# Linears with H as the stationary side: whole fp32 products in place of high and low parts

## The chip, the cores and the metric

The kernel runs on the eight cores of one Trainium2 chip. Every core computes one batch row of 512 tokens with the same program and its own copy of all weights; the cores exchange nothing. The metric is the device time of the slowest core in microseconds, lower is better.

## The reference

The input `x` has 8 rows of 512 tokens with 256 features, fp32. Four residual updates follow one another; each adds to x a function of the layer norm of x:

```
x = x + attn_a(layernorm(x))      # gated linear recurrence (RG-LRU)
x = x + ffn(layernorm(x))
x = x + attn_b(layernorm(x))      # linear recurrent unit, one step
x = x + ffn(layernorm(x))         # same weights as the first ffn

attn_a: x1 = gelu(x @ Wp1.T + bp1)
        x2 = relu((x @ Wp2.T + bp2) @ conv_w.T + conv_b)
        r, i = sigmoid(x2 @ Wa.T + ba), sigmoid(x2 @ Wx.T + bx)
        a = exp(-8 softplus(-Lam) r);  h[t] = a[t] h[t-1] + sqrt(1 - a[t]^2) i[t] x2[t]
        return (x1 * h) @ Wp3.T + bp3
attn_b: y = 2 Re(C (lam * state + gamma B u)) + D u      # linear in u for a given state
ffn:    h = x;  three blocks:
          y = gelu(layernorm(linear(h, i0)) * gamma + beta);  h = linear(y, i1) + h
        linear(v, i) = v @ (dequant(q[i]) * scale + lora).T + bias
```

All weights and activations are fp32, the six feed-forward weights are integers of 4 bits with a scale for each group of 16 and a LoRA of rank 32. Before its first use each of them is made whole on the chip, and B, C and D of the recurrent unit are folded into one 256x256 matrix.

## The kernel before, in words

**Layout.** X and its norms (NRM) have tokens in the partitions, four tiles of 128 tokens, in two pairs (j = 0, 1). H, G and their parts have features in the partitions, per pair: 2 chunks of 128 features by 256 tokens. TensorE turns from the one to the other with transposes against `ident`.

**High and low parts.** Most linears multiply in three products. A value v is split into a high part (a copy into the type fp32r, L1064 on VectorE, activation with Identity on ScalarE) and a low part, the subtraction v - high (L1067 on VectorE, L931 on GpSimd). Weights have their parts in `W[:, slot, 0 or 1]`, one slot for every weight; activations in HH/HL (of H) and GH/GL (of G). high x high, high x low of the weight and low x high are added up in PSUM. Six TensorE products of 128x128 by 128x256 result for one tile and one linear. The folds of weights (L394, L595), the LoRA products (L364) and the transposes take fp32 operands as they are.

**Two forms of a linear.** With the weight stationary (`linear_features`, and `ffb` for blocks 0 and 1) the result has features in the partitions. With the activation stationary (`linear_tokens_high` L347 and `linear_tokens_low` L350) it has tokens in the partitions: the projection back `project3`, the first linear `ffa` of every block, the recurrent unit `lru`, and the last linear `ffb_tokens_end`. All but the last of these take H; `ffb_tokens_end` takes G, and `ffb_tokens_begin` adds H itself to the bank with products against an fp32r identity (`identr`, L567), one for HH and one for HL.

**Order.** Each engine has a queue written out by hand; semaphores with counts tie them. In the feed-forwards TensorE goes through blocks b and pairs j as `ffa(b, j)`, `ffb` of the pair before, `fft(b, j)` (the transposes, with bias rows L342 between them). The first linear's result goes to ScalarE (squares L802), GpSimd (rstd L942), ScalarE (norm L810), TensorE (transposes L524), ScalarE (GELU L821), VectorE and GpSimd (GH, GL), `ffb` (L546, L550), VectorE (update of H, L1406), and then ScalarE and VectorE (HH), GpSimd and VectorE (HL) and the next block's `ffa`.

**Side work.** During the attention part and the first feed-forward, VectorE, ScalarE and GpSimd also prepare weights: dequantising (`dequant`, `scale_weight` L988, `whole_weight` L1283 to L1294), high parts (`weight_high` L715) and low parts (`weight_low`, L931), and the values of the recurrent unit (`lru_chain`, many instructions of 4 to 56 elements, which `beside` puts between others; `state_chain` for `st_out`). SyncE issues all transfers.

Of the kernel before, what the change touches and what calls it, by code (L numbers as in the profile page):

```python
# [18 lines left out]
P = 128  # L19
# [51 lines left out]
W_FF0, W_LRU = 0, NLIN  # L71
W_P1, W_CONV, W_A, W_X, W_P3 = range(NLIN + 1, NLIN + 6)
NW = NLIN + 6
# [13 lines left out]
def build_program(nc):  # L87
# [18 lines left out]
    with ExitStack() as ctx:  # L106
# [78 lines left out]
        identr = sb("identr", [P, P], F32R)  # L185
# [27 lines left out]
        lru_done, lru_hi, lru_lo = sem("lru_weight_whole"), sem("lru_weight_high"), sem("lru_weight_low")  # L213
# [3 lines left out]
        n_hi_last = sem("n_high_last")  # L217
        h_copy = [sem(f"h_copied{use}") for use in range(NUSE)]
# [7 lines left out]
        p_done, p_hi, p_lo0, p_lo1 = sem("p_done"), sem("p_high"), sem("p_low0"), sem("p_low1")  # L226
# [3 lines left out]
        b_mm, h_done, h_hi0, h_hi1 = sem("ffb_mm"), sem("h_done"), sem("h_high0"), sem("h_high1")  # L230
        h_lo0, h_lo1 = sem("h_low0"), sem("h_low1")
# [91 lines left out]
        def _(pe):  # L323
# [20 lines left out]
            def linear_tokens_high(out, slot, hi, i, k, first=False):  # L344

                for wp in range(2):
                    pe.matmul(out, hi[:, k, i * P:(i + 1) * P], W[:, slot, wp, k, :], start=(first and wp == 0), stop=False)  # L347

            def linear_tokens_low(out, slot, lo, i, k, last=True):
                return pe.matmul(out, lo[:, k, i * P:(i + 1) * P], W[:, slot, 0, k, :], start=False,  # L350
                                 stop=(last and k == KC - 1))
# [16 lines left out]
            def turn_norm(r, j):  # L368

                for t in tiles(j):  # L370
# [3 lines left out]
                    elif r != LN1 and t >= TPP:  # L374
                        pe.wait_ge(n_lo, NT * r + t - TPP + 1)
                        if r == LN4:
                            pe.wait_ge(h_copy[1], t - TPP + 1)
# [95 lines left out]
            def ffa(use, b, j):  # L473

                slot = W_FF0 + 2 * b
                out = ff_banks
                ln = NT * (LN2, LN4)[use]
                if use == 0 and j == 0:
                    pe.wait_ge(wf_hi, 2 * b + 1)
                    pe.wait_ge(wf_lo, 2 * b + 1)  # L480
# [4 lines left out]
                def high_share(i, k):  # L485
                    if b:
                        pe.wait_ge((h_hi0, h_hi1)[k], nh(use, b - 1, j) + 1)
                    else:
                        if (use, j) == (1, 1):
                            pe.wait_ge(n_hi_last, i + 1)  # L490
                        else:
                            pe.wait_ge(n_hi, ln + TPP * j + i + 1)
                    linear_tokens_high(out[i], slot, HH[j], i, k)

                def low_share(i):
                    for k in range(KC):
                        if b:
                            pe.wait_ge((h_lo0, h_lo1)[k], nh(use, b - 1, j) + 1)
                        else:
                            pe.wait_ge(n_lo, ln + TPP * j + i + 1)  # L500
# [1087 lines left out]
```

## Time and profile before

| | us |
|---|---|
| median of 3 runs | 127.88 |
| lowest and highest run | 127.26, 130.27 |
| profiled execution: span of the slowest core (core 3) | 125.7 |
| spans of the eight cores | 122.2 to 125.7 |
| TensorE, share of the span busy | 87% |
| VectorE | 81% |
| ScalarE | 59% |
| GpSimd | 50% |

The span goes from the first to the last instruction of the core; the profiled execution's own time is not listed apart from it, and the runs lie 1.5 us and more above the span. A busy TensorE is one whose matmuls are in the pipeline, not one at its peak. 8.7 MB are loaded, nearly all in the first third.

### The profile page before, as it was taken

The page shows a single profiled execution, that of the slowest core. Times are in us where ns is not written, and L with a number is a line of the kernel's source. Part 1 is how long each engine was busy: PE and PEld are TensorE (multiplying, and loading weights), DVE is VectorE, ACT ScalarE, POOL GpSimd, SP SyncE. Part 2 cuts the span into 40 slices and gives each one's busy share as a digit, 9 for nine tenths or more (in the row PEclk, how much of TensorE's full clock was granted, in tenths as well). Part 3 has the DMA queues.
Part 4 walks back from the last instruction along what each step waited for, and adds up shares of the span by engine and source line. Part 5 has one row for each costly group of instructions (what it writes and reads, how often), then busy time and mean ns, then how long its engine had stood idle before and what let it go on. Part 6 is the DMA issues. An engine that isn't in the chain of part 4 may idle for free.

```text
span 125.7 us, 2154 instructions; the slowest of 8 cores (122.2 to 125.7 us)
## 1 busy us (share of the span) xinstructions
PE 109.5 (87%) x686; PEld 94.6 (75%) x686; DVE 102.4 (81%) x334; ACT 74.1 (59%) x191; POOL 63.1 (50%) x96
## 2 busy tenths in 40 slices
PE   6619999999614999996999999989989999999991
PEld 6517999987404987895677788876777888988891
DVE  1469788999999899979899988987789977787452
ACT  5002568956490238896368678541559787788720
POOL 7335643709532696597267967921335163525300
PEclk9975569999995589999999999999999999999999
DMA  2699999996000000000000000000000000000013
GB/s 13 133 354 274 160 415 372 276 325 242 0 3 0 0 0 5 0 3 0 3 0 0 5 0 0 0 0 0 0 0 8 0 0 0 8 0 0 0 58 109
DMA packets 3823, 8.69 MB, mean 69 GB/s; under 512 B 570, under 2 KB 1092, under 8 KB 3524
## 3 DMA queue, kind: packets, MB, share of 16 engines
q1 hardware_dynamic: 3812, 8.56, 22.7%
q8 instruction: 5, 0.08, 0.2%
q14 instruction: 6, 0.05, 0.2%
HBM read 8.03 MB, written 0.52 MB: 68 GB/s over the span
## 4 chain that ended last, share of the span: by engine, by line
PE 48%; DVE 26%; POOL 7%; DMA 6%; ACT 5%; issue 5%; SPq 1%; POOLq 0%; ACTq 0%
PE A L347 8%; DMA WFOLD<-w_fold 6%; PE A L350 5%; PE B L546 5%; PE XA L595 4%; PE T L524 4%; PE B L394 3%; PE B L550 3%; POOL rstd L942 3%; POOL rstd L936 2%; DVE GH L1064 2%; PE A L342 2%; PE B L610 2%; DVE GL L1067 2%; PE T L386 2%
## 5 line engine op out<-in xcount | busy, mean ns | idle before, releaser
L347 PE MATMUL A<-W,HH 128*128 128x256 f32 x120 | 20.8, 296 | 2.4 <-DVE HH L1064 2.1
L347 PEld LDWEIGHTS A<-W,HH 128*128 128x128 f32 x120 | 17.2, 198 | 3.6 <-DVE HH L1064 2.3
L942 POOL TENSOR_TENSOR rstd<-ss,mhalf 128x1 f32<-128x1 f32 x24 | 13.5, 585 | 10.6 <-ACT SQ L802 10.6
L936 POOL TENSOR_TENSOR rstd<-ve,mhalf 128x1 f32<-128x1 f32 x16 | 8.8, 576 | 18.0 <-ACT NRM L722 12.3
L350 PE MATMUL A<-W,HL 128*128 128x256 f32 x60 | 14.6, 315 | 0.1
L802 ACT ACTIVATE SQ<-A,root_eps 128x256 f32<-128x256 f32 x24 | 11.4, 476 | 3.9 <-PE A L350 3.7
L810 ACT ACTIVATE NRM<-A,rstd 128x256 f32<-128x256 f32 x24 | 11.3, 475 | 3.9 <-POOL rstd L942 3.5
L821 ACT ACTIVATE G<-T,vec,gam 128x256 f32<-128x256 f32 x24 | 12.2, 559 | 1.4 <-PE T L524 0.8
L931 POOL TENSOR_TENSOR HL<-H,HH 128x256 fp32r<-128x256 f32 x10 | 7.9, 789 | 10.2 <-ACT HH L815 7.0
L342 PE MATMUL A<-rows_s,sel 128*128 128x256 f32 x28 | 9.9, 365 | 3.5 <-ACT X L777 3.5
L350 PEld LDWEIGHTS A<-W,HL 128*128 128x128 f32 x60 | 10.3, 198 | 1.6 <-DVE HL L1067 0.4
L722 ACT ACTIVATE NRM<-X,sbias 128x256 f32<-128x256 f32 x12 | 6.0, 505 | 8.9 <-DVE sbias L1077 8.9
L546 PE MATMUL B<-GH,W 128*128 128x256 f32 x64 | 10.3, 283 | 1.0 <-DVE GH L1064 1.0
L1406 DVE SCALAR_TENSOR_TENSOR H<-B,vec,H 128x256 f32<-128x256 f32 x16 | 7.5, 482 | 4.1 <-PE B L550 3.7
L524 PE MATMUL T<-ident,NRM 128*128 128x128 f32 x48 | 10.1, 294 | 0.4 <-ACT NRM L810 0.2
L546 PEld LDWEIGHTS B<-GH,W 128*128 128x128 f32 x64 | 8.7, 190 | 1.2 <-issue 1.2
L1067 DVE TENSOR_TENSOR GL<-G,GH 128x256 fp32r<-128x256 f32 x24 | 9.3, 415 | 0.3 <-ACT GH L745 0.3
L1064 DVE CAST GH<-G 128x256 fp32r<-128x256 f32 x26 | 8.1, 325 | 1.6 <-ACT G L821 1.4
L595 PE MATMUL XA<-CT,BN 128*128 128x256 f32 x32 | 9.1, 437 | 0.0
L342 PEld LDWEIGHTS A<-rows_s,sel 128*128 128x128 f32 x28 | 5.4, 195 | 4.6 <-issue 4.5
L595 PEld LDWEIGHTS XA<-CT,BN 128*128 128x128 f32 x32 | 6.8, 225 | 1.7 <-issue 0.7
L931 POOL TENSOR_TENSOR W<-WF,W 128x512 fp32r<-128x512 f32 x6 | 8.1, 1347 | 0.0
(240 smaller groups left out, 291.4 us busy)
## 6 DMA issues: line engine op xcount, KB each, us to landing
QI<-q SPq DMA_DIRECT2D x6, 256.0 KB, 14.9
WF<-scales SPq DMA_DIRECT2D x6, 256.0 KB, 13.7
BN<-lru_b SPq DMA_DIRECT2D x1, 1024.0 KB, 13.1
CT<-lru_c SPq DMA_DIRECT2D x1, 1024.0 KB, 16.4
X<-x SPq DMA_DIRECT2D x2, 256.0 KB, 6.9
WFOLD<-w_fold SPq DMA_DIRECT2D x1, 512.0 KB, 7.2
WGATE<-w_gates SPq DMA_DIRECT2D x1, 512.0 KB, 8.2
WP<-w_p SPq DMA_DIRECT2D x2, 256.0 KB, 9.9
```

The costliest lines, as they stand in the source:

```text
L342: return pe.matmul(out, sel[:, r], (lrow if r == R_LRU else rows_s)[:], start=first, stop=last)
L347: pe.matmul(out, hi[:, k, i * P:(i + 1) * P], W[:, slot, wp, k, :], start=(first and wp == 0), stop=False)
L350: return pe.matmul(out, lo[:, k, i * P:(i + 1) * P], W[:, slot, 0, k, :], start=False, stop=(last and k == KC - 1))
L524: ins = pe.transpose(T[:, c, (t % TPP) * P:(t % TPP + 1) * P], NRM[:, t, c * P:(c + 1) * P], ident[:])
L546: pe.matmul(B[m][:, 0:PT], W[:, slot, wp, k, m * P:(m + 1) * P], GH[j][:, k, :], start=(k == 0 and wp == 0), stop=False)
L595: ins = pe.matmul(XA[:, c, :], BN[:, half, s, c * P:(c + 1) * P], CT[:, half, s, :], start=(half == 0 and s == 0), stop=(half == 1 and s = ...
L802: act.activation(SQ[:, i], A[i][:, 0:D], ACT.Square, bias=root_eps[:], accum_out=ss[:, t:t + 1]).then_inc(sq_done, 1)
L821: act.activation(G[j][:, c], T[:, c, 0:PT], ACT.Gelu, scale=gam[:, b, c:c + 1], bias=col(V_BET + b, c)).then_inc(g_done, 1)
L931: pool.tensor_tensor(out, src, hi.bitcast(F32), ALU.subtract).then_inc(done, 1)
L936: pool.tensor_tensor(rstd[:, t:t + 1], ve[:, t:t + 1], mhalf[:], ALU.pow).then_inc(ln_rstd, 1)
L942: pool.tensor_tensor(rstd[:, t:t + 1], ss[:, t:t + 1], mhalf[:], ALU.pow).then_inc(ff_rstd, 1)
L1067: dve.tensor_tensor(out, src, hi.bitcast(F32), ALU.subtract).then_inc(done, 1)
```

## The change

The linears whose stationary side is H multiply the fp32 values of H with the fp32 weights in one product per chunk: `ffa` (weights 0, 2, 4), `project3` (WP3) and `lru` (WD). The high and low parts of H and of these five weights are no longer made, their slots in `W` and the semaphores for them go. LN1's parts stay (for `project1` and `project2`), G's parts stay, and so do those of weights 1, 3 and 5. H is copied whole from the transposed norm, on ScalarE for LN2, LN3 and the first pair of LN4, on VectorE for the second pair of LN4. `ffb_tokens_begin` adds H with fp32 products against `ident`. The low parts of weights 3 and 5 stay where they are in GpSimd's order; ScalarE's high part of weight 3 moves to block 0, pair 1.

```diff
-            def linear_tokens_high(out, slot, hi, i, k, first=False):
+            def linear_tokens_whole(out, weight, v, i, k, first=False, last=True):
+
+                return pe.matmul(out, v[:, k, i * P:(i + 1) * P], weight[:, k, :], start=first, stop=(last and k == KC - 1))
...
             def project3(j):
                 if j == 0:
-                    pe.wait_ge(lo_pool, 4)
+                    pe.wait_ge(ld["p3"], 16)
...
                     for k in range(KC):
-                        pe.wait_ge(p_hi, KC * j + k + 1)
-                        linear_tokens_high(A[i][:, 0:D], W_P3, HH[j], i, k)
-                    pe.wait_ge(p_lo0, j + 1)
-                    linear_tokens_low(A[i][:, 0:D], W_P3, HL[j], i, 0)
-                    pe.wait_ge(p_lo1, j + 1)
-                    linear_tokens_low(A[i][:, 0:D], W_P3, HL[j], i, 1).then_inc(p3_mm, 1)
+                        if j == 0 and k:
+                            pe.wait_ge(p_pool, 1)
+                        else:
+                            pe.wait_ge(p_done, j + k + 1)
+                        ins = linear_tokens_whole(A[i][:, 0:D], WP3, H[j], i, k)
+                    ins.then_inc(p3_mm, 1)
...
             def ffa(use, b, j):
...
+                def share(i, k):
                     if b:
-                        pe.wait_ge((h_hi0, h_hi1)[k], nh(use, b - 1, j) + 1)
+                        pe.wait_ge(h_done, KC * nh(use, b - 1, j) + k + 1)
                     else:
...
+                        pe.wait_ge(h_copy[ln, j], i + 1)
+                    return linear_tokens_whole(out[i], weight, H[j], i, k)
...
                 for i in range(TPP):
-                    high_share(i, 0)
+                    share(i, 0)
                 for i in range(TPP):
-                    high_share(i, 1)
-                    low_share(i)
+                    share(i, 1).then_inc(a_mm, 1)
...
                 add_row(out, R_B5)
-                for part in (HH, HL):
-                    for c in range(KC):
-                        pe.matmul(out[:, c * P:(c + 1) * P], part[j][:, c, i * P:(i + 1) * P], identr[:],
-                                  start=False, stop=False)
+                for c in range(KC):
+                    pe.matmul(out[:, c * P:(c + 1) * P], H[j][:, c, i * P:(i + 1) * P], ident[:], start=False, stop=False)
...
             def lru(j):
...
                     for k in range(KC):
-                        linear_tokens_high(lru_bank(t), W_LRU, HH[j], i, k, first=(k == 0))
-                    pe.wait_ge(n_lo, NT * LN3 + t + 1)
-                    for k in range(KC):
-                        linear_tokens_low(lru_bank(t), W_LRU, HL[j], i, k, last=False)
+                        linear_tokens_whole(lru_bank(t), WD, H[j], i, k, first=(k == 0), last=False)
... ScalarE
+            def norm_whole(r, j, some=range(TPP)):
...
+                    act.activation(H[j][:, :, i * P:(i + 1) * P], norm_bank(r, t), ACT.Identity).then_inc(h_copy[r, j], 1)
...
-            def h_high(use, b, j):
-            def lru_high():
-            act.wait_ge(ld["p3"], 16)
-            high(W_P3, WP3[:], att_hi)
...
-            weight_high(0)
-            norm_high(LN2, 0)
+            norm_whole(LN2, 0)
...
-                n = NPAIR * b + j + 2
-                if n < NLIN - 1:
-                    weight_high(n)
-                elif (b, j) == (1, 1):
-                    lru_high()
+                if (b, j) == (0, 1):
+                    weight_high(3)
... GpSimd
-            rnn_weight_low(3, W_P3, WP3[:])
             scale_weight(0)
...
             pool.tensor_tensor(H[0][:, 1], X1[0][:, 1], HS[0][:, 1], ALU.mult).then_inc(p_pool, 1)
-            p_low(0)
-            p_low(1)
             scale_weight(1)
             ln_rstds(LN2, 0)
             scale_weight(2)
-            weight_low(0)
...
-                if 1 < n < NLIN:
+                if n in (3, 5):
                     weight_low(n)
-                elif n == NLIN:
-                    lru_low()
... (h_low goes as well) VectorE
-                for c in range(KC):
-                    if j == 0 and c:
-                        dve.wait_ge(p_pool, 1)
-                    else:
-                        dve.wait_ge(p_done, j + c + 1)
-                    high(HH[j][:, c], H[j][:, c], p_hi)
-                dve.wait_ge(p_hi, KC * j + 1)
-                low(HL[j][:, 0], H[j][:, 0], HH[j][:, 0], p_lo0)
...
             def h_update(use, b, j):
...
-                beside(lru_chain, 1)
-                dve.wait_ge(h_done, KC * (n + 1))
-                high(HH[j][:, 1], H[j][:, 1], h_hi1)
-                beside(lru_chain, 1)
-                dve.wait_ge(h_hi1, n + 1)
-                low(HL[j][:, 1], H[j][:, 1], HH[j][:, 1], h_lo1)
+                beside(lru_chain, 2)
...
-            norm_low(LN2, 0)
-            norm_low(LN2, 1)
-            norm_low(LN3, 0)
-            norm_low(LN3, 1)
-            norm_low(LN4, 0)
-            norm_whole(0)
             ln_norms(LN4, 1)
-            for i, t in enumerate(tiles(1)):
-                dve.wait_ge(ln_turn, NT * LN4 + t + 1)
-                high(HH[1][:, :, i * P:(i + 1) * P], norm_bank(LN4, t), n_hi_last)
-            norm_low(LN4, 1)
-            norm_whole(1)
+            norm_whole(LN4, 1)
```

## Rows read from the trace of the kernel before

**Rows 1.** The page, part 2: granted clock of TensorE in 40 slices, in tenths.
```profile
PEclk9975569999995589999999999999999999999999
```

**Rows 2.** Timeline, a steady step: start us, duration us, engine, line, operation, count, [idle before].
```profile
102.81 0.88 PE L347 MATMUL A<-W,HH 128*128 128x256 f32 x6
102.97 0.84 DVE L1067 TENSOR_TENSOR HL<-H,HH 128x256 fp32r<-128x256 f32 x1
...
104.28 0.48 ACT L802 ACTIVATE SQ<-A,root_eps 128x256 f32<-128x256 f32 x1 [0.48 <-PE A L350]
...
105.50 0.99 ACT L810 ACTIVATE NRM<-A,rstd 128x256 f32<-128x256 f32 x2 [0.18 <-POOL rstd L942]
...
106.95 0.77 PE L347 MATMUL A<-W,HH 128*128 128x256 f32 x5
```

**Rows 3.** Timeline, GpSimd and VectorE in the attention part.
```profile
21.80 1.29 POOL L931 TENSOR_TENSOR W<-WP,W 128x512 fp32r<-128x512 f32 x1
21.90 1.22 DVE L1122 TENSOR_SCALAR lex<-logs 128x12 f32<-128x12 f32 x1
...
23.05 1.30 POOL L988 TENSOR_TENSOR WF<-WQ,WF 128x512 f32<-128x512 f32 x1
...
23.16 1.83 DVE L1128 SCALAR_TENSOR_TENSOR lex<-lex,logs 128x12 f32<-128x12 f32 x4
```

**Rows 4.** Timeline, first block of the first feed-forward.
```profile
57.90 0.71 PE L546 MATMUL B<-GH,W 128*128 128x256 f32 x4 [1.00 <-DVE GH L1064]
...
58.41 1.44 POOL L931 TENSOR_TENSOR W<-WF,W 128x512 fp32r<-128x512 f32 x1
...
58.62 1.25 DVE L1122 TENSOR_SCALAR small<-small 128x4 f32<-128x4 f32 x1
...
61.10 0.88 DVE L1406 SCALAR_TENSOR_TENSOR H<-B,vec,H 128x256 f32<-128x256 f32 x2 [0.21 <-issue]
...
62.09 0.98 PE L347 MATMUL A<-W,HH 128*128 128x256 f32 x6 [0.31 <-ACT HH L815]
```

**Rows 5.** Timeline, TensorE alone: a fold in fp32 at full clock, and what follows.
```profile
52.90 1.89 PE L595 MATMUL XA<-CT,BN 128*128 128x256 f32 x8
54.63 0.38 PE L524 MATMUL T<-ident,NRM 128*128 128x128 f32 x2
```

**Rows 6.** The chain that ended last: start us, us to the next piece, what.
```profile
71.87 1.05 PE XB L364 x4
...
99.10 0.71 PE A L347 x6
...
119.41 0.40 PE B L567 x4
```

**Rows 7.** Groups of the whole span by line and form: count | busy us, mean ns.
```profile
L347 PE MATMUL A<-W,HH 128*128 128x256 f32 x120 | 20.8, 296 | 2.4 <-DVE HH L1064 2.1 <-ACT HH L815 0.3
```

**Rows 8.** Timeline, the scans, the product and the first projection.
```profile
36.67 1.35 ACT L790 ACTIVATE WQ<-QI,minus 128x512 f32<-128x512 int32 x2
36.69 0.82 POOL L1005 TENSOR_TENSOR H<-X,HS 128x256 f32<-128x256 f32 x1 [1.98 <-DVE HS L1350]
...
36.96 1.75 DVE L1350 TENSOR_TENSOR_SCAN HS<-GA,HS,GI 128x256 f32<-128x256 f32 x2
...
39.41 1.22 PE L347 MATMUL A<-W,HH 128*128 128x256 f32 x4 [2.11 <-DVE HH L1064]
...
42.41 3.25 PE L595 MATMUL XA<-CT,BN 128*128 128x256 f32 x8
```

**Rows 9.** Timeline, last block of the first feed-forward, to the state rows.
```profile
77.04 0.88 PE L347 MATMUL A<-W,HH 128*128 128x256 f32 x6
...
80.21 1.35 POOL L931 TENSOR_TENSOR W<-WD,W 128x512 fp32r<-128x512 f32 x1
...
80.47 1.37 DVE L1128 SCALAR_TENSOR_TENSOR st_out<-CT,st,st_out 128x256 f32<-128x256 f32 x1
...
83.90 0.50 PE L347 MATMUL XA<-W,GH 128*128 128x256 f32 x2 [0.30 <-DVE GH L1064]
...
86.28 1.51 PE L610 MATMUL B<-CT,st_im 128*64 128x256 f32 x6
```

More of the change, by code:

```diff
@@ L68 @@
 LOW_ROW = 32
-W_FF0, W_LRU = 0, NLIN
-W_P1, W_CONV, W_A, W_X, W_P3 = range(NLIN + 1, NLIN + 6)
-NW = NLIN + 6
+W_FF0 = 0
+W_P1, W_CONV, W_A, W_X = range(NBLK, NBLK + 4)
+NW = NBLK + 4
 (M_TH, M_ANG2, M_COS, M_SIN, M_LMOD, M_T1, M_T2, M_Q1) = range(8)
@@ L216, in build_program @@
         ln_turn, n_hi, n_lo = sem("ln_turned"), sem("n_high"), sem("n_low")
-        n_hi_last = sem("n_high_last")
-        h_copy = [sem(f"h_copied{use}") for use in range(NUSE)]
+        h_copy = {(r, j): sem(f"h_copied_ln{r}_pair{j}") for r in (LN2, LN3, LN4) for j in range(NPAIR)}
         p1_mm, cv_mm, ra_mm, rx_mm, p3_mm = (sem(k + "_mm") for k in ("p1", "conv", "gate_a", "gate_x", "p3"))
@@ L342, in add_row, with linear_tokens_high, linear_tokens_low @@
                 return pe.matmul(out, sel[:, r], (lrow if r == R_LRU else rows_s)[:], start=first, stop=last)
-            def linear_tokens_high(out, slot, hi, i, k, first=False):
+            def linear_tokens_whole(out, weight, v, i, k, first=False, last=True):
+                return pe.matmul(out, v[:, k, i * P:(i + 1) * P], weight[:, k, :], start=first, stop=(last and k == KC - 1))
+            def linear_tokens_high(out, slot, hi, i, k):
                 for wp in range(2):
[L347 to L351, printed above, removed]
+                    pe.matmul(out, hi[:, k, i * P:(i + 1) * P], W[:, slot, wp, k, :], start=False, stop=False)
+            def linear_tokens_low(out, slot, lo, i, k):
+                return pe.matmul(out, lo[:, k, i * P:(i + 1) * P], W[:, slot, 0, k, :], start=False, stop=(k == KC - 1))
             def lora(i):
@@ L623, in lru @@
                         pe.wait_ge(x_done, NT + t + 1)
-                    pe.wait_ge(n_hi, NT * LN3 + t + 1)
+                    pe.wait_ge(h_copy[LN3, j], i + 1)
                     for k in range(KC):
-                        linear_tokens_high(lru_bank(t), W_LRU, HH[j], i, k, first=(k == 0))
-                    pe.wait_ge(n_lo, NT * LN3 + t + 1)
-                    for k in range(KC):
-                        linear_tokens_low(lru_bank(t), W_LRU, HL[j], i, k, last=False)
+                        linear_tokens_whole(lru_bank(t), WD, H[j], i, k, first=(k == 0), last=False)
                 pe.wait_ge(lrow_ready, 1)
@@ L723, in ln_squares, with norm_high @@
                                    accum_out=ve[:, t:t + 1]).then_inc(ln_ve, 1)
-            def norm_high(r, j, some=range(TPP)):
+            def norm_high(j):
+                for i, t in enumerate(tiles(j)):
+                    act.wait_ge(ln_turn, NT * LN1 + t + 1)
+                    act.activation(HH[j][:, :, i * P:(i + 1) * P], norm_bank(LN1, t), ACT.Identity).then_inc(n_hi, 1)
+            def norm_whole(r, j, some=range(TPP)):
                 for i in some:
@@ L781, in weight_high @@
                 act.wait_ge(wf_done, i + 1)
-                high(W_FF0 + i, WF[i][:], wf_hi)
+                high(W_FF0 + i // 2, WF[i][:], wf_hi)
             def dequant(i):
@@ L1095, in ln_norms, with norm_low, norm_whole @@
                     dve.tensor_scalar(NRM[:, t], X[:, t], mean, rstd[:, t:t + 1], op, ALU.mult).then_inc(ln_norm, 1)
-            def norm_low(r, j):
+            def norm_low(j):
                 for i, t in enumerate(tiles(j)):
                     part = (slice(None), slice(None), slice(i * P, (i + 1) * P))
-                    if (r, j) == (LN4, 1):
-                        dve.wait_ge(n_hi_last, i + 1)
-                    else:
-                        dve.wait_ge(n_hi, NT * r + t + 1)
-                    low(HL[j][part], norm_bank(r, t), HH[j][part], n_lo)
-            def norm_whole(j, some=range(TPP)):
-                for i in some:
-                    t = TPP * j + i
-                    dve.tensor_copy(H[j][:, :, i * P:(i + 1) * P], norm_bank(LN4, t)).then_inc(h_copy[1], 1)
+                    dve.wait_ge(n_hi, NT * LN1 + t + 1)
+                    low(HL[j][part], norm_bank(LN1, t), HH[j][part], n_lo)
+            def norm_whole(r, j):
+                for i, t in enumerate(tiles(j)):
+                    dve.wait_ge(ln_turn, NT * r + t + 1)
+                    dve.tensor_copy(H[j][:, :, i * P:(i + 1) * P], norm_bank(r, t)).then_inc(h_copy[r, j], 1)
             def linked(ins):
```

118 lines of the change are left out of this document (30 added, 88 removed).

## The prediction

> **What bounds the kernel now.** I read the slices of the page first. After the first third TensorE has nearly full slices; its granted clock is at half (1.2 of 2.4 GHz) in slices 4 and 5 and again in slices 13 and 14, about 38 to 44 us [rows 1]. Two kinds of stretch have to be told apart: those where TensorE's own queue or a loop through it sets the pace, and those where it waits for VectorE.
>
> The timeline tells them apart. From 98 us on the kernel repeats one step per block and pair: first linear (`ffa`), second linear of the pair before (`ffb`), transposes (`fft`). First linears start at 102.81 and 106.95, so a step takes 4.14 us [rows 2]. TensorE works in nearly all of it, but a loop through other engines sets its start: first linear, ScalarE's squares (104.28), GpSimd's rstd, ScalarE's norm (105.50 to 106.49), transpose, next first linear. Earlier, from 57.9 to 84 us, the same steps are longer because VectorE is held up.
>
> What holds it: a VectorE instruction that works on SBUF alone lasts until a GpSimd tensor_tensor beside it ends. A 12-element instruction takes 1.22 us beside the low part of the projection weight (`W<-WP`), and the first of the next four runs into the scale of weight 0 [rows 3]; the four-element one at 58.62 takes 1.25 us beside the low part of weight 2 [rows 4].
>
> **The price of the arithmetic.** An fp32 product of 128x128 by 128x256 is two records. Eight of them, started at 52.90, hand over to the transposes at 54.63: 1.73 / 8 = 0.216 us each, 0.432 per product [rows 5]. A high/low record costs 0.71 / 6, or 0.118 to 0.120 [rows 6]. A tile's linear was six of these, 0.72 us, and becomes four fp32 records, 0.864: +0.144 us at full clock. Four of the six are L347's; its x120 with HH stationary [rows 7] are 30 tiles, and two more write XA and XB: 32 tiles, +4.6 us of TensorE work. The identity products of `ffb_tokens_begin` were four for 0.40 us [rows 6]; four records of half of 0.216 make 0.43, +0.03 on eight tiles.
>
> The Trainium skill, FP8 and Floating Point Precision, section TensorE Precision Notes, counts four passes for true FP32, which speaks against the change. At 0.120 us a pass a tile would take 8 x 0.120 = 0.96, an estimate of +0.24, and +7.7 us in all; the records of this trace say 0.864 and 4.6.
>
> **Steady steps (four, 102.8 to 119 us).** The first linear lasted longer than its 1.44 us, since its low parts came late: VectorE's `HL` ends at 103.81, a microsecond behind the linear's start [rows 2]. From that start to the squares of its first tile were 1.47 us (102.81 to 104.28). Afterwards `H` is whole when the linear begins, and the first tile is complete with the sixth fp32 record: five at 0.216, the last taking 0.38 from start to end, 1.46, and 0.04 to 0.08 to the squares. The loop gets 0.03 to 0.07 longer: the removed wait just pays for the slower products. With the tail's three tiles, +0.35 us.
>
> **LN3 to the second feed-forward's first steps (86 to 102 us).** Few low parts are waited for here. `lru(0)` is bound by its queue: +0.29. `lru(1)` adds 0.29 too, but VectorE takes its tiles only after two norms that are 0.29 late anyway. In `ffa(1,0,0)` the wait for low parts goes and the price stays, +0.1; `ffa(1,0,1)` had no wait: +0.29. About +0.65, with the steady steps **+1.0 us**.
>
> **Start to 39.4 us.** `W_P3`'s low part leaves GpSimd, the scale of weight 0 moves into its place, and one of VectorE's two stalls goes. The first of the x4 at 23.16 lasts until GpSimd is done at 24.35, 1.19 us, the other three share 0.64: about -1.0 [rows 3]. The two scales of B, which stall VectorE next, move along. But something collides later. GpSimd no longer waits for the high part of `p`: after its product `H<-X,HS` (36.69 to 37.51) it goes straight to `scale_weight(1)`, whose input ScalarE has half way through 36.67 to 38.02 [rows 8]. That tensor_tensor of 1.3 us falls before VectorE's last scan, which works on SBUF alone. The pair of scans took 1.75 with GpSimd's product beside the first; I add 1.1, bounds 0 (VectorE keeps its turn) and 1.3. The copies ahead of TensorE save 0.3. The projection starts 1.0 + 0.3 - 1.1 = **0.2 us earlier**, bounds 1.3 and 0.
>
> **39.4 to 57.9 us.** `project3(0)` took 39.41 to 42.41 at half clock [rows 8]; eight records of twice 0.216 and a bias row of 0.2 make 3.65, +0.65, less the 0.2. Part of the fold behind it slips into the full clock, which leaves +0.2. `project3(1)` and `ffa(0,0,0)` are queue-bound: +0.29 each, 0.8 us late at 53. Then comes `ffb(0,0,0)` at 57.90, where TensorE had waited 1.0 us for `GH` [rows 4]. VectorE has lost four low parts by then, but GpSimd's scales of weights 4 and 5 follow TensorE's delay and stall it. I take **0 at 57.9**, bounds -0.4 and +0.5.
>
> **57.9 to 86.3 us.** The low part of weight 2 (58.41) goes, and with it all but 0.2 of the 1.25 us; the update `H` comes at 59.9 instead of 61.10; the first linear starts when its bias row is done, 61.6 instead of 62.09: -0.5 [rows 4]. From there to 77.04 lie three steps and one LoRA fold, 14.95 us [rows 4, 9]. Steps of 4.17 and a fold of 1.05 plus 0.2 of refill [rows 6] make 13.76: -1.2. Next, 77.04 to 83.90 ends with a wait for `GH`: the low part of `WD` at 80.21 stretches `st_out` to 1.37, and that delays X, ScalarE's square and the GELU behind it [rows 9]. Without it TensorE's queue decides: second transposes done 4.05 after the first linear's start, then three bias rows and identity products at 0.55 and one tile at 0.72, 6.45 instead of 6.86: -0.4. From 83.90 to 86.28 two waits for `GH` and `GL` go: twelve records are 1.48 instead of 2.38, -0.9 [rows 9]. Together **-3.0 us**.
>
> **Sum.** 0 - 3.0 + 1.0 = -2.0 us on a span of 125.7. The median of the runs is 127.88, 2.2 above this span; I let that stand: **125.9 us**.
>
> **Rivals.**
> - *The stalls re-form.* GpSimd's remaining tensor_tensors (the low parts of weights 1, 3 and 5, the scales) land on other VectorE instructions, as `scale_weight(1)` does, and half of the 3.0 is lost: 127.4, or 128.1 with `ffb(0,0,0)` 0.5 late and the projection no earlier. For it speaks that they keep their places in GpSimd's order; against it, that GpSimd then has long idle time. 0.22.
> - *No collision.* VectorE keeps its turn at the scans, 1.1 more is gained: 124.8. Against it: in [rows 3] two GpSimd and two VectorE instructions take turns. 0.12.
> - *The clock comes back sooner.* The projection starts after the clock has fallen, and slices 13 and 14 are at half [rows 1, 8]. If TensorE, started sooner and with denser work, gets 2.4 GHz one slice earlier, 3.1 us of work shrink to half: 124.3. The Trainium skill, TensorE: Matmul & The Clock Gate, section Why this matters for your kernels, asks for continuous work to leave 1.2 GHz, which would be this mechanism. Here TensorE was busy from 39.41 on and the clock still stayed low for most of the two slices; 0.12.
> - *Slower.* The removed halves were hidden and their VectorE and GpSimd time was idle time: from `project3` on TensorE's queue is the bound, and all 4.6 us of [rows 5, 7] come on top, less the waits within `ffa` (0.3 in each of two or three steps): 127.9 + 3.8 = 131.7. It decides if the first linears between 62 and 77 us come no closer together than now. 0.06.
> - *My case*, 125.9: 0.48, by itself 125.0 to 127.0.
>
> **Numbers.** About 2% (2.6 us) is what a measurement of this kernel can tell from no change; the forecast lies just inside. Faster by over 2% (under 125.3): the two fast rivals, 0.24, and 0.11 for the lower end of my case, 0.35. Slower by over 2% (over 130.4): 0.06. Within: 0.59. The range reaches from 123.7, below both fast rivals, to 128.4, above the re-formed stalls.
>
> **What would show it.** In the changed trace: four fp32 records of 0.216 us per tile and linear; steps of 4.15 to 4.2 us in the second feed-forward with no wait inside `ffa`; a VectorE scan of over 1.5 us ahead of the projection with `WF<-WQ,WF` beside it; the first update `H` near 60 us; the state rows (L610 before) near 83.3. I am wrong if steps come under 4.1 or over 4.3 us, if `ffb(0,0,0)` moves by more than 0.5 us, or if the half-clock stretch is not two slices.

## The result, and the profile after

The kernel became **slower**: a median of 131.61 us over six runs (131.26 to 132.47) against 128.59 for the kernel before on the same chip (six runs, 127.26 to 130.27), a ratio of 1.031 with an interval of 1.024 to 1.039. The forecast was 125.9 with a range to 128.4. The comparisons given below as ratios leave out runs of a kernel that the clock disturbed where it has others; in the result all six were disturbed, so none could be left out.

The page of the changed kernel, its slowest core (core 7; the profiled execution took 131.28 us): the span, the busy shares, the granted clock in 40 slices, the shares of the chain that ended last, and the group of the first linears in the feed-forwards (count | busy us, mean ns | idle before):

```profile
span 129.3 us, 1954 instructions; the slowest of 8 cores (119.2 to 129.3 us)
...
PE 117.9 (91%) x622; PEld 102.6 (79%) x622; DVE 83.7 (65%) x295; ACT 68.4 (53%) x174; POOL 49.9 (39%) x81
...
PEclk9999999999977988888888888888888888888888
...
PE 64%; DVE 17%; DMA 7%; issue 6%; ACT 2%; SPq 1%; POOL 0%; DVEq 0%
...
L343 PE MATMUL A<-WF,H 128*128 128x256 f32 x96 | 27.4, 438 | 0.0
```

VectorE lost 18.7 us of work (102.4 before), GpSimd 13.2, ScalarE 5.7, and 64% of the chain now lies on TensorE (48% before). That is what the change was made for. The clock row was not forecast: where [rows 1] had nines to the end, it has two sevens in slices 12 and 13, then a nine, and eights from slice 15 on, which is from 45 us (14 x 3.23) to the end. The next view is the span and mean granted clock of each core:

```profile
core 0: 121.0 us, clock 0.958
core 1: 119.2 us, clock 0.971
core 2: 120.7 us, clock 0.958
core 3: 121.9 us, clock 0.955
core 4: 128.5 us, clock 0.850
core 5: 127.4 us, clock 0.850
core 6: 128.4 us, clock 0.853
core 7: 129.3 us, clock 0.865
```

Cores 0 to 3 end at 119.2 to 121.9 us; in the kernel before the eight spans were 122.2 to 125.7. Cores 4 to 7 need seven more at a clock of 0.85. Busy time of the engines by stretch of time (the third column from the end is the granted clock), first core 7, then core 3:

```profile
40.60:45.50 4.90, 4.80 (x25) 3.88 (x24) 4.39 (x20) 1.49 (x6) 2.42 (x3) 1.00 0.00 0
45.50:85.00 39.50, 39.46 (x210) 34.26 (x211) 27.77 (x110) 23.88 (x64) 17.72 (x24) 0.81 0.01 1
85.00:129.00 44.00, 40.64 (x222) 35.02 (x220) 19.75 (x69) 23.26 (x66) 9.63 (x18) 0.81 0.04 13
```

```profile
42.80:45.50 2.70, 2.70 (x15) 2.41 (x14) 2.70 (x9) 0.27 (x2) 2.27 (x3) 1.00 0.00 0
45.50:81.50 36.00, 35.40 (x215) 30.16 (x213) 29.15 (x111) 23.63 (x65) 17.72 (x24) 1.00 0.01 2
81.50:121.20 39.70, 36.78 (x223) 30.51 (x222) 20.04 (x69) 22.98 (x66) 9.62 (x19) 1.00 0.04 14
```

Core 7 comes out of the half clock at 40.6 us (the other cores do between 38.6 and 42.7), runs at the full 2.4 GHz until 45.5, and then falls to a third level, 0.81, and keeps it to the end. Cores 4, 5 and 6 fall at 43.8, 44.0 and 45.7 us. What that costs is seen when the two cores are laid beside each other:

| from | to | before, core 3 | after, core 3 | after, core 7 |
|---|---|---|---|---|
| `project3(0)` | `ffb(0,0,0)` | 18.5 | 18.1 | 19.2 |
| `ffb(0,0,0)` | state rows | 28.4 | 26.1 | 28.1 |
| state rows | last instruction | 39.4 | 40.5 | 44.7 |

The third level costs 1.1 + 2.0 + 4.2 = 7.3 us on core 7, against the 7.4 us between the two spans. The 1.1 is what is left after a gain: core 7 leaves the half clock 3.3 us after its `project3(0)` starts, core 3 after 5.5. Core 6, which leaves it after 5.5 like core 3, takes 19.8 us from `project3(0)` to `ffb(0,0,0)`, 1.7 more than core 3. In the six runs the cores below a mean clock of 0.87 were {6, 7}, {4 to 7}, {2, 3, 6, 7}, {2, 3}, {0 to 3} and {0, 1, 4, 5}: one pair of neighbours or two, never a single core. One pair is enough to set the time, since the slowest core counts.

The Trainium skill, TensorE: Matmul & The Clock Gate, section Seeing it yourself, describes such a level: a peak-current limiter that takes a whole die to 13/16 once three of its cores run dense matmuls, and that all-zero operands don't trip. 13/16 is the 0.81 of the rows. The unit differs here: in two of the six runs a whole die of four fell, in the other four only one pair of a die, so the measurement stands against "a whole die".

### The profile page after: what moved, and what is told of

Same layout as the page of the kernel before. It is cut to its first block, busy times and chain, and to the rows that moved or that the text cites. A ratio compares the mean times of both kernels' runs of the same rounds, so it can differ in the third digit from the quotient of the medians.

```text
span 129.3 us, 1954 instructions; the slowest of 8 cores (119.2 to 129.3 us)
## 1 busy us (share of the span) xinstructions
PE 117.9 (91%) x622; PEld 102.6 (79%) x622; DVE 83.7 (65%) x295; ACT 68.4 (53%) x174; POOL 49.9 (39%) x81
## 4 chain that ended last, share of the span: by engine, by line
PE 64%; DVE 17%; DMA 7%; issue 6%; ACT 2%; SPq 1%; POOL 0%; DVEq 0%
PE A L343 24%; DMA WGATE<-w_gates 7%; PE B L530 7%; PE T L508 6%; PE XA L577 3%; PE B L534 3%; PE A L339 3%; PE XB L364 3%; PE B L592 2%; PE B L550 2%; PE B L348 2%; DVE lex L1047 1%; DVE NRM L1023 1%; PE T L384 1%; PE XA L343 1%
## 5 line engine op out<-in xcount | busy, mean ns | idle before, releaser
L343 PE MATMUL A<-WF,H 128*128 128x256 f32 x96 | 27.4, 438 | 0.0
L343 PEld LDWEIGHTS A<-WF,H 128*128 128x128 f32 x96 | 20.3, 222 | 3.0 <-ACT H L714 0.2
L530 PE MATMUL B<-GH,W 128*128 128x256 f32 x64 | 13.1, 333 | 0.0
L339 PE MATMUL A<-rows_s,sel 128*128 128x256 f32 x28 | 11.3, 416 | 0.8 <-ACT X L755 0.8
L530 PEld LDWEIGHTS B<-GH,W 128*128 128x128 f32 x64 | 10.7, 222 | 0.6
L343 PE MATMUL A<-WP,H 128*128 128x256 f32 x16 | 5.7, 495 | 4.1 <-DVE H L1284 4.1
L339 PEld LDWEIGHTS A<-rows_s,sel 128*128 128x128 f32 x28 | 6.1, 222 | 2.2 <-issue 2.0
L343 PEld LDWEIGHTS A<-WP,H 128*128 128x128 f32 x16 | 3.8, 259 | 4.9 <-DVE H L1284 4.3
L1023 DVE TENSOR_SCALAR NRM<-X,nmean,rstd 128x256 f32<-128x256 f32 x12 | 5.6, 488 | 2.7 <-POOL rstd L892 2.4
L508 PEld LDWEIGHTS T<-ident,NRM 128*128 128x128 f32 x48 | 5.6, 148 | 2.0 <-ACT NRM L784 1.6
```

The source lines that it names most:

```text
L339: return pe.matmul(out, sel[:, r], (lrow if r == R_LRU else rows_s)[:], start=first, stop=last)
L343: return pe.matmul(out, v[:, k, i * P:(i + 1) * P], weight[:, k, :], start=first, stop=(last and k == KC - 1))
L508: ins = pe.transpose(T[:, c, (t % TPP) * P:(t % TPP + 1) * P], NRM[:, t, c * P:(c + 1) * P], ident[:])
L530: pe.matmul(B[m][:, 0:PT], W[:, slot, wp, k, m * P:(m + 1) * P], GH[j][:, k, :], start=(k == 0 and wp == 0), stop=False)
```

## Experiments

Theories. **Clock**: TensorE's fp32 products of real data trip the third level, and without it the forecast's sum holds. **Density**: any denser TensorE queue trips it. **Queue bound** (the forecast's slower rival): the 4.6 us of added TensorE work come on top, whatever the clock. In what follows a "low" run is one in which a pair of cores has a mean clock under 0.87.

### First chip: which part, and is it the data

The kernel before had a median of 127.55 over seven runs, none low.

**e1_zero**: the changed kernel, all inputs zero.

```diff
+    in_maps = [{k: np.zeros_like(v) for k, v in m.items()} for m in in_maps]
```

> The changed kernel with every input array replaced by zeros: the same instructions, all operands zero. Theory L (a die-wide clock of 13/16 granted because of what TensorE's products draw, which depends on the data): no core shows a mean clock near 0.85, the slowest core's span is about 122 and the time about 124.5 us. Rival D (the lower clock comes from how densely TensorE is busy, whatever the data): one die again at 0.85, spans of 128 to 130 there, time 131 to 132.

Measured: 124.22 (123.52 to 124.69), none of 4 low, ratio 0.975 [0.969, 0.982]. The same instructions without the data show the third level in no run, and a gain like the one that the forecast looked for is there. The queue bound falls as the cause, since TensorE's queue is the same here. The changed kernel with its data was not run on this chip, so that the data decide is likely and not shown.

**e2_p3_parts**: the changed kernel, but `project3` with high and low parts as before (three products per chunk, its parts of H and of the weight back on ScalarE, VectorE and GpSimd).

```diff
-                        ins = linear_tokens_whole(A[i][:, 0:D], WP3, H[j], i, k)
-                    ins.then_inc(p3_mm, 1)
+                        pe.wait_ge(p_hi, KC * j + k + 1)
+                        linear_tokens_high(A[i][:, 0:D], W_P3, HH[j], i, k)
+                    ...
+                    linear_tokens_low(A[i][:, 0:D], W_P3, HL[j], i, 1).then_inc(p3_mm, 1)
```

> The changed kernel with the projection back (project3, W_P3, the parts of p) again in high and low parts; ffa and lru stay whole. If the fp32 products of the projection, beside the fp32 folds, are what trips the clock near 44 us, no die falls to 13/16 there and the time is about 126; if the fp32 ffa products are enough, one die is at 0.85 to 0.87 and the time 130 to 132. By the working of the prediction alone the projection's part is worth 0.5 us or less.

Measured: 124.41 (123.90 to 124.94), none of 4 low, 0.977 [0.971, 0.982].

**e3_p3_whole**: the other half, the kernel before with `project3` alone in whole fp32 products (the diff above the other way, on the kernel before).

> The kernel before with the projection back alone as whole fp32 products (its high and low parts and those of p gone, the rest as before). If the projection's fp32 products trip the clock: a die at 0.85 to 0.87 in most runs, 131 to 133 us. If ffa's products do: as the kernel before, 127 to 129. My working for this part alone: 0.4 us earlier to 0.3 later at the second linear of the first block.

Measured: 130.47 (129.77 to 131.49), **all 4 low** (pairs {0, 1} and {4, 5} twice, {4, 5}, {6, 7}), 1.025 [1.016, 1.035]. Spans and clocks of the profiled execution:

```profile
core 0: 127.7 us, clock 0.829
core 1: 129.7 us, clock 0.829
core 2: 123.3 us, clock 0.984
core 3: 121.0 us, clock 0.970
core 4: 126.8 us, clock 0.839
core 5: 127.9 us, clock 0.839
core 6: 123.4 us, clock 0.959
core 7: 122.3 us, clock 0.972
```

Two pairs, one on each die, with a high clock next to each. The eight products of `project3` in fp32 (16 records) are enough here, and with the other linears in parts afterwards the level still stays. The low cores fall between 45 and 48 us, after the stretch of projection, fold and projection, as in the changed kernel. Together, e2 and e3 show that on this chip `project3` in fp32 is the part that trips it.

**e4_more_parts**: the kernel before with two more high x high products for each tile with H stationary, 64 more records.

```diff
                     pe.matmul(out, hi[:, k, i * P:(i + 1) * P], W[:, slot, wp, k, :], ...)
+                if hi is HH[0] or hi is HH[1]:
+                    pe.matmul(out, hi[:, k, i * P:(i + 1) * P], W[:, slot, 0, k, :], start=False, stop=False)
```

> The kernel before with eight instead of six high/low products in each linear with HH stationary (high times high is added once more for each chunk, so the value is another): TensorE's queue is at least as dense as in the changed kernel, without one fp32 product more. Rival D (density trips the clock): a die at 0.85 in most runs, 135 or more. Theory L in the form that only fp32 products draw enough: clocks stay 0.93 to 0.97; 64 records more at 0.12 give at most 7.7 us, so 130 to 135 us with both dies alike.

Measured: 129.47 (128.37 to 129.97), none of 4 low, 1.015 [1.009, 1.021]. More products in parts don't trip it, so density alone is out on this chip: TensorE is busy 88% of the slowest core's span, as in an execution of the changed kernel without the third level (h1 below, 88%). The 64 records are 7.7 us of TensorE work at 0.120 and cost 1.9: in the kernel before, three quarters of it fill time in which TensorE waited or the loop did.

### Second chip: what within the stretch

Before: 127.29, five runs, none low.

**f1_zero_wp3** and **f2_zero_c**: the changed kernel with one input zero, the weight of the projection (f1) or the matrix C (`lru_c`) that the fold between the two projections multiplies (f2).

```diff
+    shared["w_p3"] = np.zeros_like(shared["w_p3"])      # f1; "lru_c" in f2
```

> The changed kernel with the projection's weight array w_p3 replaced by zeros, everything else as it is: every instruction and its place are the same, only the projection's products have a zero operand. If what the fp32 projection draws trips the lower clock, no die is near 0.85 and the time is 124 to 125 us; if it is the place or the length of the fp32 work in TensorE's queue and the rest of it is enough, one or two dies stay at 0.83 to 0.87 and the time is 130 to 132.

> The changed kernel with lru_c replaced by zeros: the folds B x C (32 fp32 records around the projection) have a zero operand, the projection's products are real. Theory S (projection and folds together draw too much): no die near 0.85, 124 to 125 us. Theory P (the projection's products alone trip it): one or two dies at 0.83 to 0.87, 130 to 132 us.

Measured: f1 125.21 with one low run of 4 (133.51 us, cores 4 and 5 at 0.823 and 0.791), ratio of the others 0.981 [0.972, 0.990]; f2 124.45, none of 3 low, 0.980 [0.972, 0.988]. The one event in f1 doesn't look like the others: a mean of 0.791 lies below every profiled core that fell at 44 to 48 us (0.829 to 0.866), so this pair probably fell much earlier, for another reason. No profile of it was taken.

**f3_fold_later**: the changed kernel, the fold moved out from between the projections.

```diff
             project3(0)
-            fold_lru(0, 1)
             project3(1)
             turn_norm(LN2, 0)
             lora(3)
+            fold_lru(0, 1)
```

> The changed kernel with the fold between the two pairs of the projection put behind the transposes and the LoRA fold that follow; the same instructions otherwise. TensorE then waits some 1 us for X before the second pair. If an unbroken stretch of fp32 products (projection, fold, projection) trips the clock, it stays at full and the time is 123.5 to 125.5 us; if the amount counts and not the order, one or two dies at 0.83 to 0.87 and 130 to 132.

Measured: 126.01 (125.31 to 127.94), none of 3 low, 0.987 [0.980, 0.995]. TensorE now waits between the projections; on one core of the profile the clock went back to half at 48.6 us, and that core was the slowest (126.0 us span, the others up to 124.3). In that run moving the fold away bought one clock loss with another. Another execution of this kernel (h3 below) has no second fall to half clock and is slower than the changed kernel all the same.

**f4_pair1_parts**: the changed kernel, `project3(0)` whole, `project3(1)` in parts.

```diff
+                    if j == 0:
+                        for k in range(KC):
+                            pe.wait_ge(*((p_pool, 1) if k else (p_done, 1)))
+                            ins = linear_tokens_whole(A[i][:, 0:D], WP3, H[j], i, k)
+                        ins.then_inc(p3_mm, 1)
+                        continue
...
```

> The changed kernel with the second pair of the projection alone in high and low parts, the first pair whole in fp32. The first pair runs in the half-clock stretch, the second after it. If the products after the clock's return count, the second pair in parts is enough: no die near 0.85, 124 to 125.5 us. If the first pair counts as well: still one die or two at 0.83 to 0.87 in some or all runs, 129 to 132.

Measured: 123.86 (123.64 to 124.58), none of 5 low, 0.975 [0.969, 0.979].

None of the four tells a cause by itself: the changed kernel was not run on this chip, and the next groups show that chips differ.

### Third chip: the changed kernel again, and f4 again

Before: 127.03, eleven runs, none low.

> The changed kernel once more, beside the next three on one chip: if the lower clock belongs to this kernel and not to the chip or the hour of its first runs, at least one pair of cores is at 0.83 to 0.87 in every run and the time is 131 to 132.5 us. If it was the chip, no core is, and the time is 123.5 to 125.

**g3_after_again** (the changed kernel): 124.58, 125.01, 125.23, 131.58, 131.69; **2 of 5 low** ({0, 1, 4, 5} and {2, 3}); ratio of the three others 0.987 [0.980, 0.993]. The profile fell on a low run, with spans of 128.2 to 129.8 on the low cores and 119.8 to 122.5 on the others. One kernel on one chip thus has two times, 6.6 us apart.

**g1_pair0_parts**: the first pair in parts, the second whole (f4 the other way).

> The mirror of f4: the projection's first pair in high and low parts, the second whole in fp32. If the fp32 products after the clock's return are what matters (fold, then second pair), some pair of cores falls to 0.83 to 0.87 in most runs, 130 to 132 us. If the length of the unbroken fp32 stretch counts (first pair, fold, second pair), half of the projection in parts is enough on either side and the time is 124 to 125.5.

Measured: 124.98 (124.17 to 125.41), none of 3 low, 0.986 [0.979, 0.993].

**g2_pair1_again** (f4 once more).

> The kernel of f4 again (changed kernel, second pair of the projection in high and low parts), for an interval: 123.5 to 124.6 us, ratio 0.970 to 0.980, no core under 0.92. If its five runs were luck, one run in five or more has a pair of cores near 0.85 and 130 us.

Measured: **2 of 6 low**, 131.70 ({0, 1} at 0.866) and 132.20 ({0, 1} at 0.791, like f1's event), median 124.29, ratio of the others 0.979 [0.972, 0.984]. What f4's five runs seemed to say, that one projection in parts is enough, doesn't hold.

**g4_low_later**: f4, with GpSimd's low part of the projection weight moved from the attention part to behind `p_low(1)`.

```diff
-            rnn_weight_low(3, W_P3, WP3[:])
             scale_weight(0)
...
             p_low(1)
+            rnn_weight_low(3, W_P3, WP3[:])
             scale_weight(1)
```

> The kernel of f4 with the low part of WP3 moved in GpSimd's order from ahead of scale_weight(0) to behind the low part of p. It leaves VectorE's exponent chain as in the changed kernel (1.0 to 1.2 us gained, the term of the prediction for the start) and keeps scale_weight(1) away from the scans (VectorE's pair of scans 1.75 and not 2.7 us). If both terms were rightly read: 122.6 to 123.4 us. If the start is set by something else: as f4, 123.9.

Measured: 122.69 (121.89 to 123.44), none of 6 low, 0.969 [0.964, 0.975]: faster than both kernels. The stall in the exponent chain can be read on core 3, in f4's kernel (with `W<-WP` and the scale of weight 0 beside it) and then in g4's:

```profile
20.01 2.35 DVE L1068 SCALAR_TENSOR_TENSOR lex<-lex,logs 128x12 f32<-128x12 f32 x4
```

```profile
19.74 0.79 DVE L1068 SCALAR_TENSOR_TENSOR lex<-lex,logs 128x12 f32<-128x12 f32 x4
```

### Fourth chip

Before: 127.75, fifteen runs (126.17 to 128.80), none low. Here nothing trips the level.

> The changed kernel, counted over five rounds or more: if the projection's fp32 products with the fold between them are the cause, a pair of cores under 0.88 in a third or more of the runs here too; runs without it at 124.5 to 125.5 us.

> The changed kernel with the projection in high and low parts: by the cause above no run or one with a pair under 0.88, median 124 to 125 us. If the chip alone decides, it has as many such runs as h1.

> The changed kernel with the fold moved behind the LoRA fold, projection whole: if the unbroken fp32 stretch matters, no run or one with a pair under 0.88, 125 to 126 us. If the projection's products alone matter, as h1.

> The kernel before with the projection alone whole in fp32: by the cause above a third or more of the runs with a pair under 0.88, those at 130 to 131 us, the rest at 126.5 to 127.5. If it takes ffa's products too, none.

| run | kernel | median | low | ratio |
|---|---|---|---|---|
| h1_after | changed | 124.41 | 0 of 6 | 0.977 [0.972, 0.982] |
| h2_p3_parts | e2 again | 125.65 | 0 of 6 | 0.980 [0.974, 0.986] |
| h3_fold_later | f3 again | 126.42 | 0 of 6 | 0.989 [0.984, 0.994] |
| h4_p3_whole | e3 again | 126.34 | 0 of 10 | 0.994 [0.990, 0.998] |

e3's kernel, slower in 4 of 4 runs on the first chip, has no low run in ten here and is a little faster than before (0.994). So the event depends on the chip or on the hour (each chip was used once), besides the program. The expected third or more of low runs in h1 and h4 missed, and with it what h2 and h3 were to show about the event. The changed kernel without it is 2.3% faster than before. Here the versions that were to avoid the event gain nothing: h2 and h3 are 1.2 and 2.0 us slower than h1.

### Fifth chip: changed kernel against g4

Before: 127.40, eleven runs, one low (131.49, cores 4 to 7 at 0.815, 0.828, 0.898 and 0.857): the kernel before can trip it too.

> The changed kernel: runs without the lower clock 124.3 to 125.6 us; a pair of cores under 0.88 and 130 us or more in two fifths of the runs if the chip is like the first ones, in none if it is like the last.

**i1_after** (changed): 124.46, 124.52, 124.94, 130.61, 131.30, 131.58, 132.00; **4 of 7 low** ({2, 3} three times, {0, 1}); ratio of the others 0.981 [0.976, 0.987].

> The kernel of g4: 122 to 123.5 us, 1.5 to 2 us under the changed kernel's undisturbed runs, since the scans are no longer beside GpSimd's scale_weight(1) (1.0) and the rest as there. With a pair under 0.88 in fewer runs than i1 if half the projection in parts lowers what is drawn; in as many if not.

**i2_low_later** (g4 again): 122.87 (122.15 to 123.51), none of 6 low, **0.966 [0.961, 0.971]**. The page of it, span and clock:

```profile
span 121.7 us, 1970 instructions; the slowest of 8 cores (119.0 to 121.7 us)
...
PEclk9985559999999599999999999999999999999999
```

Over all chips on which the clocks are listed, low runs were 12 of 24 for the changed kernel, 1 of 49 for the kernel before, 0 of 12 for g4, 2 of 11 for f4's kernel. On the three chips that ran the changed kernel beside the kernel before with the clocks listed it is 6 of 18 against 1 of 37; if both had one rate, so many of the seven would fall on the changed kernel with a chance of 0.4%. If g4 and the changed kernel had one rate on the fifth chip, all four low runs of the thirteen would fall on the changed kernel with a chance of 35 in 715, or 5%. Against f4's 2 of 11, g4's 0 of 12 says little (a chance of 0.22).

## Why the prediction was wrong, step by step

**Start to `project3(0)`.** Forecast 0.2 earlier than 39.41, with the collision as one term. The eight cores start `project3(0)`, before any of them falls to 0.81, at 34.7 to 37.3 us, those before at 35.7 to 39.4. The starts scatter by 3 to 4 us within one execution, so the 0.2 can't be read from two of them. In the kernel before and in h1 the latest start, 39.4 us in both, is on the one core that had been at half clock for 10.2 us early on (core 3 before, from 7.6 to 17.9 us; core 6 of h1, from 8.2 to 18.5); the others had 6.8 us of it at most. The collision can be read. Timeline of core 3 after (start, duration; idle before in brackets):

```profile
33.94 0.83 POOL L947 TENSOR_TENSOR H<-X,HS 128x256 f32<-128x256 f32 x1 [1.88 <-DVE HS L1275]
...
34.21 2.70 DVE L1275 TENSOR_TENSOR_SCAN HS<-GA,HS,GI 128x256 f32<-128x256 f32 x2
...
34.87 1.50 POOL L931 TENSOR_TENSOR WF<-WQ,WF 128x512 f32<-128x512 f32 x1
...
37.29 2.07 PE L343 MATMUL A<-WP,H 128*128 128x256 f32 x4 [2.67 <-DVE H L1284]
```

The pair of scans takes 2.70 in place of 1.75 [rows 8] with `WF<-WQ,WF` beside it: +0.95 for the forecast 1.1. In f4's kernel, where `p_low(1)` again stands ahead of that scale, the same core shows no collision:

```profile
35.33 1.74 DVE L1290 TENSOR_TENSOR_SCAN HS<-GA,HS,GI 128x256 f32<-128x256 f32 x2
```

g4 keeps that and also takes the low part out of the attention part, and comes 1.3 us below it on the same chip (122.69 against 123.96, the median of the four undisturbed runs of g2). The rival "no collision" falls.

**39.4 to 57.9.** The interval was forecast 0.2 longer, 0 at 57.9 against a start 0.2 earlier. On the undisturbed cores 0 to 3 it is 17.5 to 18.1 us where before all eight had 18.3 to 18.7: 0.4 to 1.0 shorter. The wait of 1.0 us for `GH` at its end [rows 4] was forecast to stay but for what the queue is late, and it is gone; TensorE goes straight from `ffa(0,0,1)` to `ffb(0,0,0)` on core 3:

```profile
53.82 1.89 PE L343 MATMUL A<-WF,H 128*128 128x256 f32 x8
55.35 0.82 PE L530 MATMUL B<-GH,W 128*128 128x256 f32 x4
```

So TensorE's queue decides, and how soon it gets the full clock. Counted from the start of `project3(0)` the full clock came back after 5.5 to 6.1 us on the eight cores before, and after 3.7 to 5.5 on cores 0 to 3. That is the rival "the clock comes back sooner". On these four cores the half-clock stretch is as long as before (6.8 us, as on all eight there) and only lies earlier; on three others (all of them later disturbed) it is 3.4 us, and so it is in h1 on five of eight, where the interval is 17.1 to 17.4 against 17.6 to 18.3 on the rest. So it comes true in part, worth about 1 us where the stretch is short. The slowest cores of h1 and i1 (starts 39.4 and 38.7 us, the latest of their eight) were among them, and took 17.2 us: 1.3 less than before, outside the forecast's bounds of -0.4 and +0.5 for `ffb(0,0,0)`.

**57.9 to 86.3.** Forecast -3.0, measured 26.1 for 28.4, **-2.3**. Timeline of core 3 after, VectorE's update and TensorE's later marks:

```profile
57.04 0.87 DVE L1323 SCALAR_TENSOR_TENSOR H<-B,vec,H 128x256 f32<-128x256 f32 x2
```

```profile
57.96 1.13 PE L364 MATMUL XB<-LORA 32*128 32x256 f32 x4
59.01 0.38 PE L339 MATMUL A<-rows_s,sel 128*128 128x256 f32 x1
59.24 0.59 PE L343 MATMUL A<-WF,H 128*128 128x256 f32 x2
```

```profile
73.04 1.89 PE L343 MATMUL A<-WF,H 128*128 128x256 f32 x8
...
79.84 0.72 PE L348 MATMUL XA<-W,GH 128*128 128x256 f32 x4
...
81.45 1.51 PE L592 MATMUL B<-CT,st_im 128*64 128x256 f32 x6
```

With `ffb(0,0,0)` at 55.35: the update H starts 1.7 us after it (forecast 2.0, before 3.2), so the stall is gone, and the first linear waits for TensorE's own queue, 3.89 after (3.7 forecast, 4.19 before): -0.3. From there to 73.04 are 13.80 us, forecast 13.76. Then the step that missed: 73.04 to 79.84 is 6.80, forecast 6.45, before 6.86. The queue was supposed to decide there; the chain of waits shows that the loop through ScalarE and GpSimd does (start, us to the next piece), and the timeline has the second transposes with their wait:

```profile
73.21 1.31 PE A L343 x6
74.54 0.57 ACT SQ L776 x2
75.18 1.51 POOL rstd L898 x2
76.72 0.48 ACT NRM L784
77.25 0.44 PE T L508 x2
```

```profile
77.25 0.44 PE L508 MATMUL T<-ident,NRM 128*128 128x128 f32 x2 [0.35 <-ACT NRM L784]
```

TensorE's second transposes wait 0.35 us for this norm. They start 4.21 after the linear (77.25 less 73.04) and hand over at 77.44, 4.40 after it, where the forecast had them finished at 4.05: that is the 0.35 of the miss. The two rstds of GpSimd take 1.5 us here, and 1.1 in other steps and in this place before; why is open. The last piece, 79.84 to 81.45, is 1.61 (1.48 forecast, 2.38 before), -0.77 for -0.9.

**State rows to the end.** Forecast +1.0, measured 40.5 for 39.4, +1.1. The steady steps are in the same chain of waits of core 3, and then in that of core 7:

```profile
98.98 1.73 PE A L343 x8
...
103.14 1.73 PE A L343 x8
```

```profile
104.40 2.10 PE A L343 x8
...
108.91 2.10 PE A L343 x8
```

Eight fp32 records are 1.73 us, 0.216 each as [rows 5] gave, and the step is 4.16, inside the forecast 4.15 to 4.2. The pass price of 0.96 per tile that was weighed beside it falls: two tiles take 1.73, not 1.92. On core 7 the eight are 2.10 and the step is 4.51. The linears alone get 0.37 longer and the step 0.35.

**The sum and the failed step.** Without the third level the changed kernel has 124.41 against 127.75, 125.01 against 127.03 and 124.52 against 127.40 on three chips (-3.3, -2.0, -2.9), where the forecast had -2.0. Direction and size are right, but partly because two misses offset each other. The slowest core of h1 starts `project3(0)` where core 3 did before (39.4), takes 17.2 for 18.5 to `ffb(0,0,0)`, 26.1 for 28.4 to the state rows and 40.5 for 39.4 from there: 0, -1.3, -2.3 and +1.1, together -2.5 (a span of 123.2 for 125.7), where the forecast had -0.2, +0.2, -3.0 and +1.0. `ffb(0,0,0)` was forecast not to move and came 1.3 us earlier; the gain of 3.0 was 0.7 too large.

What turned a gain into a loss, and so the step that failed, is the one that carried the clock of [rows 1] over unchanged past 44 us. The clock had been asked about only between half and full; the forecast changed the kind of TensorE's products in just the stretch where the clock comes back, and costed the kind by duration alone. The runs showed a granted clock of 0.81 in its place, from 43.8 to 45.7 us on to the end: a missing term of +7 us on one or two pairs of cores. It is a term of chance: from 6 of 6 runs on the chip of the result to none of 6 on another. The rival of 0.06 that ended near the measured value (131.7) was right by accident: its mechanism, the removed waits hidden, is refuted by e1 and h1, where the work is the same and the time is 124.2 to 124.4.

**Of the list of what would show it**, the records, the scan over 1.5 us with `WF<-WQ,WF` beside it, and the step length came as said. The first update came 1.7 us after `ffb(0,0,0)` for the 2.0 in the forecast, and the state rows 26.1 for 25.4. All three signs of being wrong fired: steps over 4.3 us on the low cores (4.51); a half-clock stretch shorter than two slices on three of eight; and `ffb(0,0,0)` moved by more than 0.5 us, from 57.9 to 55.35 on core 3 (2.1 of it by an earlier start), to 56.5 on the slowest core and to 56.55 on h1's. They name TensorE's pace, its clock and the stretch ahead of the first feed-forward, and none names this level.

**What stays open.** What exactly trips the level. On the first chip of the experiments it was the fp32 `project3` (e3 4 of 4 low, e2 and the kernel before none of 4 and 7). That it takes real data is likely (e1, all zeros, 0 of 4 there) and not shown, since the changed kernel itself was not run on that chip. Whether the fold beside the projection has a share (f2, f3 and g1 had no low run in three each) isn't settled by so few runs on chips that differ. Whether it is the chip or the hour isn't either, nor whether g4 is free of the event or only rarely hit. The kernel before had three of its six runs in the result at 129.3 to 130.3 us; their clocks aren't listed, so whether they are this event is open.

## What to carry to other kernels

Replacing products in parts by fp32 products can be costed by record durations, and engines freed from copies give back what their stalls cost; but look at the granted clock of every core and over several runs and chips before you believe a median, since one pair of cores at 13/16 sets the time of all eight. Where TensorE's work is dense and comes out of a slow stretch, count in a forecast a case with this clock to the end, with its price taken from the TensorE-bound intervals. When an operation leaves a slow helper engine's order, move what is left so that nothing long lands on the last critical instruction of its neighbour: here moving one such instruction was worth 1.3 us, beside the 2 to 3.3 us of the large edit.

## What the runs showed of the hardware

- A third granted level of TensorE, 0.81, that comes at 43.8 to 45.7 us on cores 4 to 7 of the changed kernel and stays to the end of the program. It strikes neighbours in pairs ({0, 1}, {2, 3}, {4, 5}, {6, 7}), sometimes both pairs of a die, more often one.
- Whether it strikes differs from run to run and from chip to chip: the changed kernel had 6 of 6, 2 of 5, 0 of 6 and 4 of 7 low runs on four chips, and e3's kernel 4 of 4 and 0 of 10 on two.
- TensorE's slower products are in part absorbed: in e3's kernel, where VectorE sets much of the pace, the low cores take 29.0 for 28.1 us from `ffb(0,0,0)` to the state rows and 42.8 for 39.4 from there on; in the changed kernel 28.1 for 26.1 and 44.7 for 40.5. Of these two kernels the one with the fuller TensorE queue pays more for this level.
